# First expert stage of a four-block network: second products token-major, with routing weights applied per partition

**Trace summary.** One profiled execution on the slowest core, in us unless ns is written; L12 is line 12 of the kernel. 1 busy time (PEld: TensorE's weight loads), 2 busy tenths in 40 slices (PEclk: granted clock), 3 DMA queues, 4 the chain that ended last, 5 costly groups with the idle time before them and its releaser, 6 DMA issues.

```text
span 560.4 us, 11541 instructions; the slowest of 8 cores (551.2 to 560.4 us)
## 1 busy us (share of the span) xinstructions
PE 523.2 (93%) x4440; PEld 404.6 (72%) x4440; DVE 373.5 (67%) x701; ACT 343.4 (61%) x681; POOL 215.5 (38%) x234
## 2 busy tenths in 40 slices
PE   2889999999999888999999999999999999898897
PEld 2667887787755457788988889986654697666685
DVE  3696757656755548777786666664657489628985
ACT  2466665566556756777775666664756574328785
POOL 3354554445315562333333222234200358006933
PEclk9999999999999999999999999999979999859999
DMA  7932211212100000000000000200720000001200
GB/s 207 307 113 59 73 62 58 64 58 78 44 6 6 1 1 0 1 2 1 1 1 2 1 1 1 76 2 11 215 99 0 1 1 1 2 0 48 104 2 19
DMA packets 12430, 24.23 MB, mean 43 GB/s; under 512 B 4320, under 2 KB 5944, under 8 KB 11992
## 3 DMA queue, kind: packets, MB, share of 16 engines
q1 hardware_dynamic: 12376, 23.49, 13.8%
HBM read 22.95 MB, written 0.28 MB: 41 GB/s over the span
## 4 chain that ended last, share of the span: by engine, by line
PE 75%; DVE 12%; ACT 3%; issue 3%; PEldq 3%; POOL 2%; PEld 1%; DMA 1%; SPq 0%; POOLq 0%; DVEq 0%; ACTq 0%
PE ps L316 11%; PE ps L317 10%; PE ps L318 10%; PE ps L1002 6%; PE ps L684 5%; PE ps L707 5%; DVE moe_hl L312 4%; PE ps L719 3%; PE ps L695 3%; PEldq L441 3%; PE ps L664 1%; POOL prob L2290 1%; PE ps L671 1%; PE ps L818 1%; PE ps L681 1%
## 5 line engine op out<-in xcount | busy, mean ns | idle before, releaser
L2354 POOL TENSOR_SCALAR prob<-prob,rsum 128x128 f32<-128x128 f32 (+3 forms) x64 | 47.9, 748 | 117.4 <-DVE rsum L1593 117.4
L312 DVE TENSOR_TENSOR pTl<-ps,pTh 128x512 fp32r<-128x512 f32 (+2 forms) x96 | 50.3, 552 | 46.2 <-ACT pTh L2104 45.9
L1934 ACT ACTIVATE uT<-ps,gshift,grstd 128x1024 f32<-128x1024 f32 (+1 forms) x32 | 36.8, 1150 | 43.5 <-PE ps L707 43.4
L2272 POOL TENSOR_TENSOR prob<-prob,sum 128x512 f32<-128x512 f32 x32 | 34.3, 1072 | 69.7 <-DVE sum L1434 62.8
L2104 ACT ACTIVATE pTh<-ps 128x512 fp32r<-128x512 f32 (+2 forms) x96 | 43.6, 489 | 24.9 <-PE ps L1002 24.3
L2095 ACT ACTIVATE prob<-ps,nmax 128x128 f32<-128x128 f32 (+3 forms) x64 | 47.5, 743 | 8.3 <-DVE nmax L1587 8.2
L312 DVE TENSOR_TENSOR moe_hl<-moe_h,moe_hh 128x512 fp32r<-128x512 f32 x48 | 47.9, 1022 | 6.9 <-ACT moe_hh L2176 5.3
L1416 DVE TENSOR_REDUCE max<-ps 128x8 f32<-128x512 f32 x32 | 22.0, 689 | 40.4 <-PE ps L684 40.4
L1587 DVE TENSOR_REDUCE nmax<-ps 128x1 f32<-128x128 f32 (+3 forms) x64 | 48.0, 749 | 0.2 <-PE ps L992 0.2
L1002 PE MATMUL ps<-ident,prob 128*128 128x128 f32 x288 | 43.2, 277 | 0.9 <-POOL prob L2354 0.8
L684 PEld LDWEIGHTS ps<-k,qm 64*64 64x64 f32 x1024 | 33.1, 137 | 11.0 <-issue 11.0
(11 more groups left out here) (353 smaller groups left out, 1376.1 us busy)
## 6 DMA issues: line engine op xcount, KB each, us to landing
xwin<-in_xwin SPq DMA_DIRECT2D x32, 256.0 KB, 2.7
moe_w<-in_moe_w SPq DMA_DIRECT2D x2, 2048.0 KB, 13.5
X<-in_x SPq DMA_DIRECT2D x4, 512.0 KB, 8.5
moe_cb<-rows SPq DMA_DIRECT2D x4, 512.0 KB, 5.4
wqkvT<-in_wqkv SPq DMA_DIRECT2D x1, 1536.0 KB, 12.6
moe_w<-in_moe_w SPq DMA_DIRECT2D x2, 512.0 KB
taps<-in_taps SPq DMA_DIRECT2D x1, 928.0 KB
wmaskf<-in_wmask SPq DMA_DIRECT2D x1, 512.0 KB
```

Of the source, the lines that this page charges most:

```text
L312: return eng.tensor_tensor(dst, whole, high.bitcast(F32), ALU.subtract)
L1934: act.activation(dst.rearrange("p h s q -> p s h q"), src.rearrange("p u (m h q) -> p (u m) h q", h=H0, q=QB), ACT.Identity, bias=gshift[: ...
L2354: pool.tensor_scalar(pr, pr, rsum2[:, s % 4:s % 4 + 1], 1.0, ALU.mult, ALU.mult).then_inc(nm_done, 1)
```

**Old kernel.**

| what | value |
|---|---|
| measured time, median of 3 | 560.98 us (559.53 to 561.62) |
| the profiled execution | 562.18 us, its span 560.4 us |
| spans of the 8 cores in it | 551.2 to 560.4 us |
| busy: PE, DVE, ACT, POOL | 523.2, 373.5, 343.4, 215.5 us |
| first expert stage, first PE matmul of a first product | at 397.05 us |
| first and last PE matmul of a second product | at 407.9 and 436.22 us |
| first PE matmul of the next stage | at 439.31 us |
| in 396 to 441 us, per unit (x16): DVE multiply and low part | 0.690 and 0.689 us |
| in the same stretch: ACT gelu and rounding | 0.693 and 0.624 us |
| POOL, one low part of 128x512, at 384.06 us | 1.29 us |

**Computes.**

```python
logits = tokens @ router_w.T
rw, re = top_k(softmax(logits), 2); rw = rw / rw.sum(-1)
combine[token, re] = rw                       # 8 weights per token, 2 of them not zero
out = tokens
for e in range(8):
    h = gelu(tokens @ w1[e] + b1[e])          # 128 -> 128, exact gelu
    y = h @ w2[e] + b2[e]                     # 128 -> 128
    out = out + combine[:, e:e + 1] * y
```

**Patch.** The second product is turned around: the gelu's high and low parts (128 channels by 128 tokens) are the stationary operand and the expert's second weights the moving one, so the result has tokens on the partitions and a unit takes 4 x 3 matmuls of 128 columns. The routing weight is then a scalar per partition, and DVE sums `part * weight + dev` from PSUM in four 128x128 pieces. The spreads, their selector, the weighting of the gelu and the rounding pass are gone. ACT makes the gelu twice from PSUM, once whole and once rounded; POOL makes the low part; the residual's first sum moves from POOL to DVE. After each tile the token-major sums are turned back by four matmuls with the identity onto the bank that holds the biases. ACT's early weight copies of the second mixture move behind the loop. The diff without the removed allocations and semaphore names (banks 0 to 3 hold first products, 4 to 6 second products, 7 and 0 the turned sums):

```diff
@@ -455,13 +453,12 @@
 
         UNITS1 = 2 * E
         EARLY1, EARLY2 = 7, 6
-        HIGH_LAG = 6
         DOWN_LAG, WEIGH_LAG = 4, 2
+        TURNED = (7, 0)
 
         LAG0 = 3
 
         BEFORE5, BEFORE_A = 2, 4
-        HIGH_AT = 16
 
         MASKS_AT = 11
         FOLDS = (0, 2, 1, 3)
@@ -1044,7 +1041,7 @@
             def turn_weights(m, t):
 
                 for c in range(4 * t, 4 * t + 4):
-                    mm = pe.transpose(ps[0:PARTS * E, 6 + t, :].bitcast(BF16)[:, c % 4 * P:(c % 4 + 1) * P],
+                    mm = pe.transpose(ps[0:PARTS * E, 7, :].bitcast(BF16)[:, c * P:(c + 1) * P],
                                       m.wp[:, c, :, :].rearrange("p j e -> p (j e)"), identb[:])
                 mm.then_inc(wT_mm, 1)
 
@@ -1060,46 +1057,54 @@
                     x = m.cols[t]
                     in_parts(pe, ps[:, u % 4, :], m.w1h[:, e, :], m.w1l[:, e, :], xh[:, x], xl[:, x]).then_inc(up_mm, 1)
 
-                def spread(u):
-
-                    t, e = divmod(u, E)
-                    wait(pe, hw_out, u - 1)
-                    if u < 2:
-                        pe.wait_ge(wT_out, u + 1)
-                    pe.matmul(ps[:, 6 + u % 2, :], sel[:, e, :], m.wT[:, t * TT:(t + 1) * TT], start=True, stop=True).then_inc(cb_mm, 1)
-
-                def biases(t):
-
-                    if t == 0:
-                        pe.wait_ge(b2_ready, 1)
-                    for j in range(PARTS):
-                        pe.matmul(ps[:, 4 + t, :], m.b2p[:, j, :], m.wT[:, t * TT:(t + 1) * TT], start=(j == 0), stop=False)
-
                 def down(u):
+
                     t, e = divmod(u, E)
                     if t == 0 and e % 4 == 0:
                         pe.wait_ge(wl_out, e // 2 + 2)
                     pe.wait_ge(h_out, u + 1)
-                    in_parts(pe, ps[:, 4 + t, :], m.w2h[:, e, :], m.w2l[:, e, :], m.hh[:, u % 4, :], m.hl[:, u % 4, :],
-                             start=False, stop=(e == E - 1)).then_inc(dn_mm, 1)
+                    wait(pe, acc_done, u - 2)
+                    for c in range(TT // P):
+                        x = slice(c * P, (c + 1) * P)
+                        mm = in_parts(pe, ps[:, 4 + u % 3, x], m.hh[:, u % 4, x], m.hl[:, u % 4, x], m.w2h[:, e, :], m.w2l[:, e, :])
+                    mm.then_inc(dn_mm, 1)
+
+                def biases(t):
+
+                    if t == 0:
+                        pe.wait_ge(b2_ready, 1)
+                        pe.wait_ge(wT_out, m.tiles)
+                    else:
+                        pe.wait_ge(g_out, UNITS1 - 3)
+                    for j in range(PARTS):
+                        pe.matmul(ps[:, TURNED[t], :], m.b2p[:, j, :], m.wT[:, t * TT:(t + 1) * TT], start=(j == 0), stop=False)
+
+                def turn_sums(t):
+
+                    pe.wait_ge(acc_done, E * (t + 1))
+                    for c in range(TT // P):
+                        x = slice(c * P, (c + 1) * P)
+                        mm = pe.matmul(ps[:, TURNED[t], x], dev[:, t, x], ident[:], start=False, stop=(c == TT // P - 1))
+                    mm.then_inc(turn_mm, 1)
 
                 for u in range(EARLY1):
                     up(u)
                 pe.wait_ge(wp_ready, 1)
                 for t in range(m.tiles):
                     turn_weights(m, t)
-                spread(0)
-                spread(1)
-                biases(0)
                 for u in range(UNITS1):
                     if u + EARLY1 < UNITS1:
                         up(u + EARLY1)
-                    if u + 2 < UNITS1:
-                        spread(u + 2)
-                    if u == E - 2:
+                    if u == 2:
+                        biases(0)
+                    if u == E + 2:
+                        turn_sums(0)
+                    if u == UNITS1 - 1:
                         biases(1)
                     down(u)
-                idle(12, 0)
+                idle(4, 1)
+                turn_sums(1)
+                idle(4, 1)
                 end_stage(pe, k)
 
             def experts2(m, k):
@@ -1654,9 +1659,9 @@
                 if not m.first:
                     dve.tensor_tensor(m.w[:], m.ex[:], inverse, ALU.mult).then_inc(wp_ready, 1)
                     return
-                dve.tensor_tensor(m.wp[:, :, 0, :], m.ex[:], inverse, ALU.mult)
-                link(dve.tensor_tensor(m.w[:], m.ex[:], inverse, ALU.mult))
-                link(dve.tensor_tensor(m.w[:], m.w[:], m.wp[:, :, 0, :], ALU.subtract))
+                link(dve.tensor_tensor(m.ex[:], m.ex[:], inverse, ALU.mult))
+                link(dve.tensor_copy(m.wp[:, :, 0, :], m.ex[:]))
+                link(dve.tensor_tensor(m.w[:], m.ex[:], m.wp[:, :, 0, :], ALU.subtract))
                 link(dve.tensor_copy(m.wp[:, :, 1, :], m.w[:]))
                 dve.tensor_tensor(m.wp[:, :, 2, :], m.w[:], m.wp[:, :, 1, :], ALU.subtract).then_inc(wp_ready, 1)
 
@@ -1665,30 +1670,30 @@
                 dve.wait_ge(xh_done, NORM_OUT[1] + 2)
                 low(dve, xl[:, m.cols[1]], XN[:, m.cols[1]], xh[:, m.cols[1]]).then_inc(xl_done, 1)
 
-                def weigh(u):
-
-                    dve.wait_ge(g_out, u + 1)
-                    dve.wait_ge(cb_mm, u + 1)
-                    h = m.h[:, u % 8, :]
-                    dve.tensor_tensor(h, ps[:, 6 + u % 2, :], h, ALU.mult).then_inc(hw_out, 1)
-
-                def low_h(u):
-                    dve.wait_ge(hh_out, u + 1)
-                    low(dve, m.hl[:, u % 4, :], m.h[:, u % 8, :], m.hh[:, u % 4, :]).then_inc(h_out, 1)
+                def add_weighted(u):
+
+                    t, e = divmod(u, E)
+                    dve.wait_ge(dn_mm, u + 1)
+                    wait(dve, acc_done, u)
+                    for c in range(TT // P):
+                        x = slice(c * P, (c + 1) * P)
+                        part, weight = ps[:, 4 + u % 3, x], m.ex[:, 4 * t + c, e:e + 1]
+                        if e == 0:
+                            ins = dve.tensor_scalar(dev[:, t, x], part, weight, None, ALU.mult)
+                        else:
+                            ins = dve.scalar_tensor_tensor(dev[:, t, x], part, weight, dev[:, t, x], ALU.mult, ALU.add)
+                    ins.then_inc(acc_done, 1)
 
                 def add_experts(t):
 
-                    dve.wait_ge(dn_mm, E * (t + 1))
-                    if t == 0:
-                        dve.wait_ge(xa_start, 1)
+                    dve.wait_ge(turn_mm, t + 1)
                     x = XO[:, m.cols[t]]
-                    dve.tensor_tensor(x, ps[:, 4 + t, :], x, ALU.add)
-
-                weigh(0)
+                    dve.tensor_tensor(x, ps[:, TURNED[t], :], x, ALU.add)
+
                 for u in range(UNITS1):
-                    if u + 1 < UNITS1:
-                        weigh(u + 1)
-                    low_h(u)
+                    add_weighted(u)
+                    if u == 4:
+                        link(dve.tensor_tensor(XO[:], XO[:], XN[:], ALU.add))
                     if u == E + 3:
                         add_experts(0)
                 add_experts(1)
@@ -2124,23 +2129,21 @@
 
             def copy_weights(m, t):
 
-                act.wait_ge(wT_mm, m.t0 + t + 1)
-                act.activation(m.wT[:, t * TT:(t + 1) * TT], ps[0:PARTS * E, 6 + t, :].bitcast(BF16)[:, 0:TT], ACT.Copy)\
+                act.wait_ge(wT_mm, m.t0 + m.tiles)
+                act.activation(m.wT[:, t * TT:(t + 1) * TT], ps[0:PARTS * E, 7, :].bitcast(BF16)[:, t * TT:(t + 1) * TT], ACT.Copy)\
                    .then_inc(wT_out, 1)
 
             def experts1(m, k):
                 router(m)
 
                 def gelu(u):
+
                     t, e = divmod(u, E)
                     act.wait_ge(up_mm, u + 1)
                     wait(act, h_out, u - 7)
-                    act.activation(m.h[:, u % 8, :], ps[:, u % 4, :], ACT.Gelu, bias=m.b1[:, e, 0:1]).then_inc(g_out, 1)
-
-                def high_h(u):
-                    act.wait_ge(hw_out, u + 1)
+                    act.activation(m.h[:, u % 8, :], ps[:, u % 4, :], ACT.Gelu, bias=m.b1[:, e, 0:1])
                     wait(act, dn_mm, u - 3)
-                    act.activation(m.hh[:, u % 4, :], m.h[:, u % 8, :], ACT.Copy).then_inc(hh_out, 1)
+                    act.activation(m.hh[:, u % 4, :], ps[:, u % 4, :], ACT.Gelu, bias=m.b1[:, e, 0:1]).then_inc(g_out, 1)
 
                 def high_weight2(n):
 
@@ -2148,18 +2151,14 @@
                     w, h = ((moe2.w1, moe2.w1h), (moe2.w2, moe2.w2h))[j]
                     act.activation(h[:, e, :], w[:, e, :], ACT.Copy).then_inc(wh_out, 1)
 
-                for n in range(UNITS1 + HIGH_LAG):
-                    if n < UNITS1:
-                        gelu(n)
-                    if n == HIGH_AT:
-                        wait_loaded(act, MOE2)
-                    if HIGH_AT <= n < HIGH_AT + 2 * BEFORE5:
-                        high_weight2(n - HIGH_AT)
-                    if n == EARLY1 - 1:
+                for n in range(UNITS1):
```

(26 more changed lines are left out.)

**Predicted.** TensorE was taken to set the time in the first expert stage. Eight turns (25 us), 0.7 and 12 us from 405.3 gave 443 against 436.5; with 1 us of clock, 7.5 us longer: 568.5 us, range 562.5 to 579.

**Effect.** The edit cost 5.2% of the run time.

| | measured |
|---|---|
| after, median of 4 runs | 590.0 us (589.46 to 590.33) |
| before, measured beside it, median of 4 | 561.3 us (559.53 to 570.48) |
| ratio after / before | 1.0522, 95% interval 1.0494 to 1.055 |

What follows compares the result with a forecast made beforehand.

Steps and rivals of the forecast that it cites:

- Direction and loop: First expert stage: TensorE idles while ScalarE makes the gelu; 3.1 us a turn, eight turns, 25 us; chance of slower 0.83.
- Short matmuls: Second products on TensorE: twelve 128-column matmuls at 0.11 us take 1.3 us instead of 0.7, cancelling what the spreads gave.
- The schedule at full clock: First expert stage: second products start near 405.3 us, then 25 + 0.7 + 12, ending at 443 against 436.5 before.
- The tail: End of the stage: stays near 3 us, with a VectorE sum and transposes in place of dummy matmuls.
- The clock: TensorE in the first expert stage: half clock, as in 405 to 410 before, adds 1 to 3 us more.
- The strongest way to the other side: Idle gaps overlap more: turn of 2.4 us, slow-clock stretch avoided, kernel at 558 us; faster by over 0.5% had 0.09.

**Why the prediction was wrong.**

The main cause of the measured outcome is a loop in the order of work, and what it does to TensorE's clock. A unit is one expert's first product, gelu and second product for one tile. The rounded gelu of unit u+3 waits for the second product of unit u-1, the first product of unit u+7 waits for that gelu, and on TensorE it stands ahead of the second product of unit u. With first products put six units ahead instead of seven, and nothing else changed, the kernel took 559.4 us instead of 590.0, against 561.8 before. About 20 of these 31 us are the clock, the rest the waits themselves.

Point by point:

- **Direction and loop: right.** The kernel was forecast to become slower by this loop. Its turn was put at 3.1 us; it takes 3.03 us on the core that kept its clock.
- **Short matmuls: right.** Twelve matmuls of 128 columns were put at 0.11 us each, since each has its own weight load, and that was to cancel what was saved with the spreads (the matmuls that copy a routing weight to all partitions). Counted from one start to the next they take 0.11 us (12 in 1.3 us), and with the loop opened a unit takes 2.04 us against 1.91 before. The Trainium skill, page "TensorE: Matmul & The Clock Gate", section "Back-to-back issue gap", says that in a stream of weight loads and matmuls both set the spacing, and gives about 81 ns for 128 columns. The rows, with a weight load for each matmul, show more, 111 ns.
- **The schedule at full clock: right.** The first second product was forecast at 405.3 us and their end at 443 us; on the core that kept its clock the first starts at 405.6 and the last matmul at 443.2. The tail, put near 3 us, took 3.6 us (443.2 to 446.8).
- **The clock: wrong, and this is the step that failed.** The prediction took half clock as something of a few microseconds, as in the stretch from 405 to 410 us before, and added 1 to 3 us. In the profiled execution seven of eight cores were granted half clock in the stage; on the slowest it lasted from about 412.5 to 467 us. The core that kept it had a span of 565.1 us and the slowest 587.3 us, and with dummy matmuls, whose results nobody uses, put into the loop's waits the kernel took 570.7 us instead of 590.0: the term is 19 to 22 us. The time of the slowest core counts, so one core with its clock kept helps nothing.
- **Why it lasts.** A loop makes its wait anew in every turn. A full-clock turn has PE wait 0.78 us of 3.03; at half clock a turn is 4.88 us and has the same wait, and no core got its clock back while this loop turned. After the loop come eight second products, nearly all short matmuls. PE is busy in 5.00 of 5 us there and six of the seven cores were still granted 0.50; the seventh got its clock back in the middle of them. From the last first product to the last second product the core at full clock took 12.6 us and the slowest 23.9 us; so 11 of the 21 us between the two stages (37.6 and 59.0 us) were lost where nothing waits. That the recurring wait brings the clock down is shown by the two changes that took it away; why it stays down after the loop, and why one core kept it, is not.
- **The strongest way to the other side**, a turn of 2.4 us at full clock with 558 us, did not come; only a kernel without the loop came near that time. The turn was right, so was the sum at full clock, and the range was still missed, since its upper end had no room for a long stretch at half clock.

The rival to this account was that the short matmuls halve the clock by themselves. They do not in this change: with the loop opened all of them remain, PE is busy without a break, and the clock stays at 1.00. But they are no innocent part. In the kernel before, with only its second products cut into 128-column matmuls, the time was 595.8 us, and on four cores a clock that had fallen at the start of the stage did not return for over 65 us, where with 512-column products it was back within ten. And waits are enough without them: in the kernel before, with 512-column products and a loop with a wait of 0.84 us in each turn, the time was 589.2 us; one core was at half clock for 61 us there, another got its clock back in the middle of the loop.

The Trainium skill, page "TensorE: Matmul & The Clock Gate", section "A second HAM failure mode: psum-queue depth-cycling", says that short idle spells between groups of matmuls, if they come often enough, make the clock switch between its levels. The traces agree that waits of 0.8 us are enough when they recur each turn. The slowest core of this change shows one stretch of 54 us at the lower level in place of a switching back and forth, which one core showed once with the 512-column loop (down, up at 420 us, down again near 440).

What remains open: whether short matmuls lower a full clock without any wait. With the loop opened they ran so for 30 us and it held; in the old order, with a spread and two waits of about 0.1 us in each unit, it fell on every core of the profiled execution sooner or later. How much of the clock's loss would stay if the loop were open but the clock had fallen before the stage was not tried.

**What to carry to other kernels.**

When the ring of a producer is shortened or its work is moved behind another engine's release, write down who waits for whom over several units, and look for a closed loop through TensorE's program order; an item more of lead can close one, as seven units ahead did where six did not. Price such a loop at both clocks: here a turn took 3.03 us at 2.4 GHz and 4.88 us at 1.2 GHz, one core of eight showed the first throughout, and the slowest sets the time. If a wait can't be removed, dummy matmuls in it are worth their place: here they took back 19 of 29 us.

**What was not expected of the hardware.**

- The granted clock of a core with no waits at all stayed at 0.50 for over 20 us (440 to 464 us), with PE busy in 5.00 of 5 us, nearly all of it 128-column matmuls with a weight load each. On one other core it returned after 8 us of the same work.
- The same program on eight cores of one chip got two clocks in one execution: one core held 1.00 through a stage in which seven were halved. Up to the fall its turns were like the others' (3.13 and 3.00 us on the core that kept its clock, 3.12 and 3.00 on the slowest), and no run shows what told them apart.
